# The causal mask of the transposed score tiles: from GpSimd's product on the probabilities to a product on TensorE

**Profiler page.** How to read it: one execution, slowest core, us unless ns; L and a number is a source line. 1 busy time by engine, 2 the same in 40 slices (tenths; PEclk the granted TensorE clock), 3 DMA queues, 4 the chain that set the end, 5 groups by cost and what they waited for, 6 DMA issues and landing times.

```text
span 149.0 us, 4912 instructions; the slowest of 8 cores (147.4 to 149.0 us)
## 1 busy us (share of the span) xinstructions
PE 141.1 (95%) x2052; PEld 99.1 (66%) x2052; DVE 110.2 (74%) x167; ACT 101.3 (68%) x203; POOL 63.7 (43%) x116
## 2 busy tenths in 40 slices
PE   5997998999999999999999999999999999999981
PEld 5953485776666676676676576666766777677750
DVE  2646979999989997999998999965999971120021
ACT  3025366732939877885786955997887898999900
POOL 7812150569996999447007500192047010470000
PEclk9999599999999999999999999999999999999999
DMA  4799999400000000000000001000100000010001
GB/s 138 172 255 295 292 276 319 117 4 2 2 5 2 4 4 2 4 0 4 0 7 0 4 0 36 5 7 0 37 4 0 4 4 2 4 37 4 4 0 35
DMA packets 7077, 7.81 MB, mean 52 GB/s; under 512 B 1040, under 2 KB 5776, under 8 KB 7056
## 3 DMA queue, kind: packets, MB, share of 16 engines
q1 hardware_dynamic: 7056, 7.51, 17.8%
HBM read 6.92 MB, written 0.52 MB: 50 GB/s over the span
## 4 chain that ended last, share of the span: by engine, by line
PE 81%; DVE 6%; DMA 5%; issue 2%; ACT 2%; SPq 2%; POOL 1%; DVEq 0%; POOLq 0%
PE psO L885 23%; PE ps L837 15%; PE ps L853 12%; PE ps L868 5%; DMA x_sb<-x_keys 5%; PE ps L939 3%; PE ps L762 3%; PE ps L930 3%; PE ps L747 2%; PE ps L767 2%; PE ps L900 2%; PE ps L840 1%; PE ps L808 1%; PE ps L919 1%; PE ps L909 1%
## 5 line engine op out<-in xcount | busy, mean ns | idle before, releaser
L663 DVE TENSOR_REDUCE pmax<-ps 128x2 f32<-128x1024 f32 (+1 forms) x64 | 71.0, 1154 | 4.0 <-PE ps L837 2.1
L837 PE MATMUL ps<-k_st,q_st 64*128 64x512 f32 (+3 forms) x160 | 34.9, 428 | 0.7 <-ACT q_st L516 0.6
L853 PE MATMUL ps<-q_st,k_st 64*128 64x512 f32 (+3 forms) x108 | 26.6, 398 | 0.0
L532 ACT ACTIVATE prob<-ps 128x512 f32<-128x512 f32 (+3 forms) x44 | 21.4, 535 | 5.4 <-PE ps L853 4.9
L837 PEld LDWEIGHTS ps<-k_st,q_st 64*128 64x128 f32 x160 | 16.3, 186 | 8.1 <-issue 3.1
L532 ACT ACTIVATE x_sb<-ps 128x512 f32<-128x512 f32 (+3 forms) x36 | 17.4, 548 | 2.3 <-PE ps L853 2.1
L885 PE MATMUL psO<-prob,v_sb 128*17 128x128 f32 (+3 forms) x576 | 18.4, 265 | 0.0
L853 PEld LDWEIGHTS ps<-q_st,k_st 64*128 64x128 f32 x108 | 14.3, 185 | 4.5 <-issue 1.4
L885 PEld LDWEIGHTS psO<-prob,v_sb 128*17 128x17 f32 x576 | 13.2, 97 | 5.7 <-issue 3.4
L448 POOL TENSOR_SCALAR x_sb<-x_sb 128x256 f32<-128x256 f32 x12 | 4.8, 402 | 25.4 <-ACT x_sb L532 19.9
L540 ACT ACTIVATE prob<-ps 128x1024 f32<-128x1024 f32 x14 | 14.2, 1036 | 1.9 <-PE ps L868 1.9
(11 more groups left out here) (94 smaller groups left out, 249.4 us busy)
## 6 DMA issues: line engine op xcount, KB each, us to landing
x_sb<-x_keys SPq DMA_DIRECT2D x3, 512.0 KB, 8.0
turns<-rope SPq DMA_DIRECT2D x4, 256.0 KB, 6.2
turns<-rope SPq DMA_DIRECT2D x8, 128.0 KB, 6.8
w<-w_freq SPq DMA_DIRECT2D x1, 516.0 KB, 7.9
x_sb<-x_keys SPq DMA_DIRECT2D x2, 256.0 KB, 3.0
dft_sb<-dft SPq DMA_DIRECT2D x1, 512.0 KB, 8.1
xo<-x_own SPq DMA_DIRECT2D x1, 512.0 KB, 9.8
out_rows<-xo SPq DMA_DIRECT2D x4, 128.0 KB, 1.7
```

The costliest lines, as they stand in the source:

```text
L532: nc.scalar.activation(prob_slot(g)[:, h, 0:w], bank[:, 0:w], ACT.Exp).then_inc(S["s_free"], 1)
L663: nc.vector.reduce_max(flat[:, :, at], two[:, :, 0:w], AX.X).then_inc(S["a_free"], 1)
L837: last = mm(two[:, h, at:at + w], q_st[half(h), p, b * CT + t, :, :].rearrange("j r q -> j (r q)"), k_st[half(h), p, first:first + w], sta ...
L853: mm(bank[:, 0:R * w], k_st[half(h), p, t * P:(t + 1) * P], q_st[half(h), p, b * CT + s0 // QT:(b + 1) * CT, :, :].rearrange("j t r q -> j ...
```

**Starting point.**

- time, median of 3 runs: 151.48 us (151.29 to 152.01)
- profiled execution: 150.81 us, span 149.0 us
- TensorE busy: 141.1 us (95%)
- VectorE busy: 110.2 us (74%)
- ScalarE busy: 101.3 us (68%)
- GpSimd busy: 63.7 us (43%)

**Task.**

```
xn = layernorm(x)                                # x: 2 x 2048 x 256
q, k, v = xn @ wq, xn @ wk, xn @ wv              # 16 query heads, 4 key heads of 16
q, k = rope(q), rope(k)
scores = (q . k) * 16**-0.5
attn = softmax(where(key <= query, scores, -inf))
out = x + (attn . v) @ wo + real(ifft(fft(xn) @ w)) + bias
```

**Change tried.** GpSimd's clamp and product are left out, and with them the two semaphores. Each diagonal transposed tile gets one more product per head, which adds `mask` (-1e30 where the key lies behind the query) to its first 128 columns before the exponential. The product with the values then waits for the exponential alone. `PLAN` and `BANKS` are written anew, with the same jobs in another order.

```diff
     PLAN = (
-        "SNXSttkuNvXRLtStkmmuRmNOmvXaHLFaaSttmmmmaaNakaRsdaaXbbubasbHbattaLabakaRbbBppMmmsabbHubabaBmmabababb"
+        "SNXtStNuXkRttkvSLuONmXmRmmttvaHaLakmaammmRsFaHaadsSNBaBdLaBapXbamabBapppaBmmetstemaaakaaBppBaRbbBppu"
...
     )
...
-            def mask_own(g):
-
-                pool.wait_ge(S["s_free"], S_AT["b", g, 1] + 1)
-                span = prob_slot(g)[:, :, 0:P]
-                nc.gpsimd.tensor_scalar(span, span, FINITE, 0.0, ALU.min, ALU.max).then_inc(S["limited"], 1)
-                pool.wait_ge(S["limited"], MASKS.index(g) + 1)
-                blk = span.rearrange("k h (r q) -> k h r q", r=R)
-                seen = const_sb[:, TABLE_SEEN].rearrange("k (h r q) -> k h r q", h=1, r=1).broadcast_to([P, 2, R, QT])
-                nc.gpsimd.tensor_tensor(blk, blk, seen, ALU.mult).then_inc(S["masked"], 1)
...
 score_columns:
-                mm(bank[:, 0:R * w], k_st[half(h), p, t * P:(t + 1) * P], q_st[half(h), p, b * CT + s0 // QT:(b + 1) * CT, :, :].rearrange("j t r q -> j (t r q)"),
-                   start=True, stop=True).then_inc(S["s_full"], 1)
+                own = t >= CT * b
+                last = mm(bank[:, 0:R * w], k_st[half(h), p, t * P:(t + 1) * P], q_st[half(h), p, b * CT + s0 // QT:(b + 1) * CT, :, :].rearrange("j t r q -> j (t r q)"),
+                          start=True, stop=not own)
+                if own:
+                    last = mm(bank[:, 0:P], mask[half(h), :], one[half(h), :, :].rearrange("j r q -> j (r q)"), start=False, stop=True)
+                last.then_inc(S["s_full"], 1)
...
 score_both:
+                own = t >= CT * b
                 for h in range(2):
                     last = mm(two[:, h, 0:R * w], k_st[half(h), p, t * P:(t + 1) * P], q_st[half(h), p, b * CT + s0 // QT:(b + 1) * CT, :, :].rearrange("j t r q -> j (t r q)"),
-                              start=True, stop=True)
+                              start=True, stop=not own)
+                if own:
+                    for h in range(2):
+                        last = mm(two[:, h, 0:P], mask[half(h), :], one[half(h), :, :].rearrange("j r q -> j (r q)"), start=False, stop=True)
                 last.then_inc(S["s_full"], 1)
...
 values:
-                if t >= CT * b:
-                    pe.wait_ge(S["masked"], MASKS.index(g) + 1)
-                else:
-                    pe.wait_ge(S["s_free"], S_AT["b", g, 1] + 1)
+                pe.wait_ge(S["s_free"], S_AT["b", g, 1] + 1)
```

**Forecast.** The prediction took TensorE, busy almost throughout from 36 to 130 us, as the bound: 151.5 us plus 2.1 for added products, less 0.6 for GpSimd waits and 0.4 for the new order, gave 152.6 us, range 150.0 to 154.4.

**Effect.** Change in run time: +1.5%.

The changed kernel takes 153.90 us (median of 4 runs, 152.91 to 154.76) against 151.75 us for the kernel before: a ratio of 1.0152, with a 95% interval of 1.0103 to 1.0200. It is slower: by 2.3 us by that ratio, by 2.15 us by the two medians.

A forecast was written before the change was run, and what follows sets the result against it.

The forecast's parts named there:

- TensorE sets the time between 36 and 130 us: TensorE is busy in practically every microsecond there, so the time is its work plus few gaps at start and end.
- The price of the products, 2.1 us: 64 added mask products on TensorE, 33 ns each from the chain of waits: 1.4 to 3 us, likeliest 2.1.
- 0.04 us for a mask pair: Timeline stretch from 49.43 to 49.94 us: a mask pair takes about 0.04 us, cited as agreeing with the price.
- The 0.6 us to be won from GpSimd: Removing GpSimd's clamps and products saves the 0.6 us that TensorE's weight loads waited for the product.
- The 0.4 us to be won by the new order: New job order wins back some of TensorE's 2.0 us idle between 12 and 36 us and lost clock: 0.4 us.
- The clock that the prediction wanted back: TensorE's granted clock of 0.93 between 12 and 36 us, partly regained by the new order, within the 0.4 us.
- The sum, 152.6 us: Whole kernel: 151.5 plus 2.1 for products, less 0.6 for GpSimd waits, less 0.4 for the new order.
- The two gains that it took off: Subtracted from the time: 0.6 us of waits on GpSimd and 0.4 us from the new order of jobs.
- The way to the other side, 3 us from a better start: First 36 us: no low-clock dip and fewer gaps return 3 us, giving about 150.0; faster by over 0.5% had 0.25.

**Why the prediction came out as it did.**

The main cause of the 2.3 us is the 64 added products on an engine that was already full: with the order of before left as it was and only the mask moved to TensorE, the kernel took 153.89 us against 153.90 us for the whole change. Between two fixed jobs of TensorE (the first product of the Fourier branch and the last job that mixes the rows) these products stretch the order of before from 110.3 to 111.9 us, and doubling them to 113.6. The new order of jobs does not win this back: with no mask at all it is itself slower than the old order, 153.29 us against 151.81. The two losses do not add up, since both orders end at a span of 150.4 us with the products, on cores whose clock was full throughout (148.3 before).

- **That TensorE sets the time between 36 and 130 us held.** It was busy there for all but 0.2 to 0.4 us before and after, and added work showed in the time at once.
- **The price of the products, 2.1 us from the 33 ns that the chain of waits gave the old mask products, was of the right size and too high.** Measured between the two jobs they cost 1.65 us (26 ns each) in the old order and 1.02 us (16 ns each) in the new, where 42 of the 64 come in pairs and not 14, by the medians of eight cores; the span at the full clock rose by 1.8 us in the old order (148.6 to 150.4). The timeline that the prediction cited in support did not agree with 33 ns: 0.04 us for a mask pair is 20 ns a product, or 1.3 us for 64, and that was nearer.
- **The 0.6 us to be won from GpSimd failed.** With the mask left out altogether in the old order the ratio was 0.9999. The listed waits were of weight loads alone, and in the kernel before no product of TensorE is listed as waiting for GpSimd's product. Without the mask TensorE's idle time between the two jobs stayed at 0.4 us. So 36 us of GpSimd's time (32 clamps of 0.40 us and 32 products of 0.73) were worth nothing.
- **The 0.4 us to be won by the new order failed, with its sign.** With no mask in either, the new order lost 1.5 us by the medians and 0.8 us between the two jobs, where TensorE was idle for 0.9 us and not 0.4. Its VectorE is full from 90 to 110 us (19.45 of 20.00 us, where the old order had 16.13) and the chain of waits runs through it there, but that this makes the loss is not shown. The clock that the prediction wanted back did not come with the order: from 12 to 24 us the granted clock was 0.86 to 0.88 on one core of the profiled execution before and on one after, and 1.00 on the others.
- **The sum, 152.6 us, has the right sign and is 1.3 us low.** The two gains that it took off, 1.0 us together, did not come, and 0.27 us lie in the base, as a fourth run moved the median of the kernel before from 151.48 to 151.75 us. The products were priced 1.1 us above what they cost in the new order, and the new order's own loss, 0.8 us, was left out; that these two errors nearly cancel is luck.
- **The way to the other side, 3 us from a better start, did not happen.** The first Fourier product starts at 30.56 to 32.36 us on the eight cores before and at 31.61 to 34.33 us after. That is no better start; whether the order makes it worse is not shown, since the order of before with the products on TensorE had 30.82 to 34.37 us.

The Trainium skill, in "TensorEngine Tiling (Array Packing)", section "Tiling Modes", says that tiles of the array work independently and can load weights and multiply in parallel. The traces agree for the two heads, whose mask products lie in the two halves of 64 rows: with the products of one head doubled (from one to two) the next score product started 0.09 us behind the first of them where it was 0.04 us, and with those of two heads doubled (from two to four) it was 0.10 us where it was 0.04 us. One more product of one head and one more of both cost about the same. Doubling all of them fits that: it cost 1.66 us in the old order, which has 50 single products and 7 pairs, and 1.25 us in the new one, with 22 and 21, or 29 ns for each single or pair in both.

**What to carry to other kernels.**

Work that the trace shows on an engine off the path is free as long as the order of jobs leaves it its time; moving it to the full engine is paid for, here with 1.0 to 1.65 us for 64 small products. Before crediting such a removal with the waits that the trace lists, leave the work out and look, above all where only weight loads waited: here 0.6 us listed were 0.0 us measured. A rewritten order is a change of its own, and an order written for short latencies can depend on them (171.56 us when GpSimd's mask was put back into the new order).

**What was not expected of the hardware.**

The cost of a mask product is far under its record: 0.23 us long in the trace, 16 to 26 ns in the time. The rows that show it are those of the two-head product behind a score product in the changed kernel (core 2):

```profile
52.88 0.23 PE L858 MATMUL ps<-one,mask 64*128 64x128 bf16 x2
52.92 0.48 PE L818 MATMUL ps<-k_st,q_st 64*128 64x512 f32 x2
```

and, with the products doubled, in TensorE's timeline of the new order (core 2):

```profile
53.27 0.29 PE L860 MATMUL ps<-one,mask 64*128 64x128 bf16 x4
53.37 0.48 PE L818 MATMUL ps<-k_st,q_st 64*128 64x512 f32 x2
```

For one head, the old order with 64 products (core 4):

```profile
49.28 0.23 PE L838 MATMUL ps<-one,mask 64*128 64x128 bf16 x1
49.32 0.47 PE L818 MATMUL ps<-k_st,q_st 64*128 64x512 f32 x1
```

and with 128 (core 4):

```profile
48.98 0.28 PE L839 MATMUL ps<-one,mask 64*128 64x128 bf16 x2
49.07 0.47 PE L818 MATMUL ps<-k_st,q_st 64*128 64x512 f32 x1
```

One core of the eight, slowed near its start, often sets the time: over all executions of the kernel before, cores with a mean granted clock of 0.980 to 0.993 had a median span of 149.6 us where those at 1.000 had 148.3 us. The delay lies ahead of the first Fourier product. In the changed kernel that product started at 34.33 us on the slowest core, whose clock was 0.88 from 12 to 24 us, and at 31.74 us on a core at the full clock; from there to the last mixing job the two took 112.15 and 112.13 us. Whether the clock alone made the delay is open, as the slow core's TensorE was also busy for less of the first 12 us (7.93 against 9.65 us). A difference of 1 us between two kernels is better read from cores of equal clock, or from a stretch between two fixed jobs behind the start.
